# The second row's score tiles moved behind the output projection, its context products between the queries, its matrices two tiles later

## The chip, the cores and the metric

One Trainium2 chip, eight cores, one program on each, with no exchange between them. Each core works on two of the 16 batch rows. The metric is the device time of the slowest core in microseconds; 160.46 us is the median of three runs before the change. TensorE (PE in the rows) does matrix products into eight PSUM banks; VectorE (DVE), ScalarE (ACT) and GpSimd (POOL) do the rest; SyncE (SP) issues transfers. Every engine takes its instructions strictly in the order written for it, and waits on semaphores.

## The reference, cut to what matters

A decoder layer of three blocks, each followed by `layernorm(x + block(x))`: a state-space block, a cross attention of x on a context, and a gated feed-forward block. The change touches the second block, whose heart for one batch row is

```python
qh = softmax(Wq @ x, per head over its 64 channels) * SCALE
kh = softmax(Wk @ ctx, over the 512 columns)
context = einsum('bhdn,bhen->bhde', kh, Wv @ ctx)   # per head, 64 x 64
out = einsum('bhde,bhdn->bhen', context, qh)
out = Wo @ out + bo, then divided by its norm, times g * sqrt(64)
```

The keys depend on the context alone, so the kernel prepares them, for both rows, while the first block is still running. The queries need x1, the output of the first layer norm.

## The kernel before, in words

**The scan loop.** The first block's recurrence runs as 32 units (16 channel pieces by two rows). For each unit TensorE makes the drive (`drive`, two products of 512 columns), VectorE scans (L762), GpSimd multiplies the state by C (`products`, L395) and, for most pieces, adds halves (`halve`, L402), and TensorE sums the products over the states (`sum_states`, L1075). The last unit's products are VectorE's (L773). `project_out` (L1088) adds one of eight channel pieces to the block's output; the eighth ends the loop, and its semaphore `out_full` starts the layer norm.

**The keys.** A table, `KEY_PLAN`, says at which loop step each engine does a part of the key work of row j (0 or 1). Per row these are: four `key` tiles for the maxima; four `pos` tiles, the scores with the maxima taken off (three products of 512 columns each, L1121 to L1124, into the two banks of `att_ps` in turn), each followed by ScalarE's exponential into `ek` (L564); `ctx`, four products of `ek` with the context, accumulated in one bank (L1133); a copy of it, `gt` (L569); and `mat`, two tiles (L1142) that join it with the value and output weights. VectorE takes reciprocals of the sums (`rz`, L797) and ScalarE scales the matrices into `mt` (`late_mat`, L631). For row 1, `ctx` and `mat` are written out by hand behind the loop, not in the table.

**Behind the loop.** VectorE takes the statistics of the output (L847, L849), ScalarE the inverse root (L453, L455), VectorE writes x1 (L841) in two pieces. Then come eight query tiles t, four channel pieces by two rows: TensorE `queries(t)` into three banks in turn (L1224); VectorE `query_maxima`, `subtract_maxima` into a ring of four `xq` slots (L858, L864); ScalarE `exp_queries` (L601); VectorE sums and reciprocals (L870, L877); GpSimd the product `eq` (L436); TensorE the transposes `queries_by_channel` (L1235); ScalarE their copy (L607); TensorE `attention_out` with `mt` (L1249). `subtract_maxima(t)` for t of 4 or more waits for `eq(t - 4)`, the slot's last reader.

**Transfers.** GpSimd issues the up weights (`uw`) when all sums are done and the down weights (`dw`) when `out_full` is set and all 22 key tiles are made, ahead of its first `eq`:

```python
            pool.wait_ge(out_full, 1)
            pool.wait_ge(att_full, len(ATT))
            load_ffn("dw", dw, down_w)
```

SyncE waits for the same two before it loads the feed-forward scales `gs` and `ds`. `keep_busy` is a product whose result nobody reads.

Of the kernel before, what the change touches and what calls it, by code (L numbers as in the profile page):

```python
# [15 lines left out]
P = 128  # L16
B, L, H = 16, 64, 512
BC = B // CORES
KC = H // P
# [18 lines left out]
LAG, GATED_LAG, OUT_LAG, OUT_FIRST = 3, 2, 3, 20  # L38
HALVED = range(1, DUOS - 3)
VALUE, GATES = 2, 7  # L40
WARM_UP, WARM_PREP, WARM = 16, 8, 4
X1_PARTS, EQRING = [slice(0, 128), slice(128, 512)], 4
X2_HALVES = [slice(0, 256), slice(256, 512)]
LN_EPS, RMS_EPS = 1e-5, 1e-6
# [7 lines left out]
ATT = [f"{n}.{j}" for j in range(BC) for n in KEY_USES]  # L52


KEYS_ELSEWHERE = [(0, "ready"), (BC - 1, "ctx"), (BC - 1, "mat")]
READY_STEP, KEY_STEP = {1: 18}, {0: 7, 1: 20}
KEY_PLAN = {
# [15 lines left out]

def key_work(engine, step):
    return [(name, j, c) for j in range(BC) for name, c, after in KEY_PLAN[engine]
            if (j, name) not in KEYS_ELSEWHERE
            and (READY_STEP if name == "ready" else KEY_STEP)[j] + after == step]


# [9 lines left out]
def decoder(nc, x_tok, x_t, ctx, ctx_t, w_in, consts, w_x, w_dt, w_out,  # L89
            wq, wk, wv, wo, bo, gain, gate_w, up_w, down_w, gate_s, up_s, down_s, out):  # L90
    with ExitStack() as whole:
# [350 lines left out]
        def _(act):  # L442
# [7 lines left out]
            def inverse_root(to, var, eps, n):  # L450

                act.wait_ge(ln_step, 2 * n + 2)
                act.activation(to, var, ACT.Ln, bias=eps).then_inc(ln_log, 1)  # L453
                act.wait_ge(ln_log, n + 1)
                act.activation(to, to, ACT.Exp, scale=-0.5).then_inc(ln_root, 1)  # L455
# [124 lines left out]
            for s in range(UNITS):  # L580
# [12 lines left out]
                if s == GATES:  # L593
                    gates()

            inverse_root(rstd[:, :], mv[:, 1:2], eps_ln[:, :], 0)
            keys("ctx", BC - 1, 0)

            def exp_queries(t):
                act.wait_ge(q_sub, t + 1)  # L600
# [2 lines left out]
            def queries_by_channel(t):  # L603
                act.wait_ge(eq_t_full, t + 1)
                if t >= EQRING:
                    act.wait_ge(ao_full, (t - EQRING) // BC + 1)
                act.activation(eq_t[:, t % EQRING, :, :], bank[2 + t % 2][:, :].rearrange("p (c t) -> p c t", c=KC),  # L607
                               ACT.Copy).then_inc(eq_t_done, 1)
# [16 lines left out]
            def late_mat(c):  # L625
                j = BC - 1
                held, free = att_filled(act, f"mat{c}.{j}")
                act.wait_ge(rz_done, 2 * j + c + 1)
                for k in range(2):
                    for r in (0, 64):  # L630
                        ins = act.activation(mt[j][r:r + 64, 2 * c + k, :],  # L631
                                             held[r:r + 64, k * (P + 1) + r:k * (P + 1) + r + 64], ACT.Copy,
                                             scale=rz[r:r + 64, 2 * c + k:2 * c + k + 1])
                ins.then_inc(free, 1)

            for t in range(TILES + 4):
                if t == 7:
                    attention_out(0)
                if t == 9:
                    attention_out(1)  # L640
                if t >= 4:
                    queries_by_channel(t - 4)
                if t < TILES:
                    exp_queries(t)
                if 1 <= t <= 2:
                    late_mat(t - 1)
                if t == 9:
                    inverse_norm(0)
            attention_out(2)
# [38 lines left out]
        def _(dve):  # L688
# [212 lines left out]
            for t in range(TILES + 7):  # L901
                if t < TILES:
                    query_maxima(t)
                if 2 <= t < TILES + 2:
                    query_sums(t - 2)
                if t == TILES - 1:
                    invert_sums(t - 2)
                if t < TILES:
                    subtract_maxima(t)
                if t == 1:  # L910

                    for c in range(2):
                        keys("mat", BC - 1, c)
                if 2 <= t < TILES + 2 and t != TILES - 1:
                    invert_sums(t - 2)
                if t == TILES + 1:
                    last_queries()
                if t >= 10 and t % BC == 0:
                    residual_x2((t - 10) // BC)
# [59 lines left out]
        def _(pe):  # L979
# [130 lines left out]
            def keys(name, j, c):  # L1110
# [15 lines left out]
                if name == "ctx":  # L1126
                    if c == 0:
                        fill(f"ctx.{j}")
                        need(pe, f"ctx_t{j}")
                        att_read_pe(f"pos2.{j}")  # L1130
                        att_read_pe(f"pos3.{j}")
                    to = att_ps[ATT.index(f"ctx.{j}") % 2]
                    mm = pe.matmul(to[0:65, :], ctx1[j][:, c, :], ek[:, c, :], start=(c == 0), stop=(c == KC - 1))  # L1133
                    if c == KC - 1:
                        mm.then_inc(att_full, 1)
# [10 lines left out]
            def att_read_pe(name):  # L1146
                att_read(pe, name)
# [40 lines left out]
            for s in range(UNITS + LAG + OUT_LAG):  # L1188
# [22 lines left out]
                for d in range(DC):  # L1211
                    if out_step(d) == s:
                        project_out(d)
            for c in range(KC - 1):
                keys("ctx", BC - 1, c)

            def queries(t):
                c, j = t // BC, t % BC
# [50 lines left out]
            every = range(KC)  # L1269
            queries(0)  # L1270
            queries(1)
            keys("ctx", BC - 1, KC - 1)
            queries(2)
            for c in range(2):
                keys("mat", BC - 1, c)
            queries(3)
            keep_busy(1, prep_ps[:, :])
            queries(4)
            keep_busy(1, prep_ps[:, :])
            queries(5)  # L1280
            queries_by_channel(0)
            queries(6)
            queries_by_channel(1)
# [136 lines left out]
```

## Time and profile before

| | |
|---|---|
| three runs | 160.37, 160.46, 162.9 us |
| the profiled execution | 160.65 us |
| its span, slowest core (core 2) | 158.9 us |
| spans of the eight cores | 155.8 to 158.9 us |
| busy, share of span | PE 88%, DVE 65%, ACT 58%, POOL 55% |

The span is the time from a core's first to its last instruction; the 1.75 us between it and the execution's time lie around it. Rows are of core 2. Products are pipelined in the records: one's end overlaps the next one's start, so that the distance between starts is what a product costs in a dense run.

### The profile page before, as it was taken

What the parts mean: (1) busy time and instruction counts of PE and PEld (TensorE: products, weight loads), DVE (VectorE), ACT (ScalarE), POOL (GpSimd) and SP (SyncE); (2) the same over time, 40 slices, a digit from 0 to 9 for tenths busy, and PEclk for the clock granted to TensorE, in tenths of its full rate; (3) what the DMA queues carried; (4) which work ended last, traced back from release to release, by engine and by line L of the source; (5) the groups of instructions that cost most, each with busy time, mean ns of one, the idle gap of its engine ahead of it and who ended that gap; (6) DMA issues with size and microseconds to landing.
All of it is one profiled execution on the core that took longest, in us unless ns stands there. A gap on an engine that the chain in (4) does not pass through costs nothing.

```text
span 158.9 us, 3213 instructions; the slowest of 8 cores (155.8 to 158.9 us)
## 1 busy us (share of the span) xinstructions
PE 140.4 (88%) x878; PEld 107.0 (67%) x878; DVE 103.3 (65%) x205; ACT 92.4 (58%) x255; POOL 86.7 (55%) x95
## 2 busy tenths in 40 slices
PE   6969888899999459999999999999998789999950
PEld 6969777679976348658677796242376528889850
DVE  0054835698899796968999470489996443364562
ACT  3035487899999978949665400148578725145411
POOL 7960038969999999999999961106562000000000
PEclk9999999999999999999999999999999999999996
DMA  3999999258820896000000000599999700000001
GB/s 45 232 317 268 223 311 184 71 204 252 343 72 0 285 372 271 0 4 0 0 0 4 0 0 0 173 303 338 364 330 381 267 0 4 0 2 0 0 0 66
DMA packets 6640, 22.58 MB, mean 142 GB/s; under 512 B 2736, under 2 KB 3264, under 8 KB 5600
## 3 DMA queue, kind: packets, MB, share of 16 engines
q1 hardware_dynamic: 5440, 11.02, 24.4%
q0 software_dynamic: 864, 11.01, 19.7%
q10 hardware_dynamic: 320, 0.36, 1.3%
q8 instruction: 7, 0.11, 0.3%
q14 instruction: 9, 0.07, 0.1%
HBM read 22.12 MB, written 0.27 MB: 141 GB/s over the span
## 4 chain that ended last, share of the span: by engine, by line
PE 44%; DMA 15%; POOL 13%; issue 10%; DVE 8%; ACT 4%; SPq 3%; DVEq 1%; POOLq 0%; ACTq 0%
POOL prod L395 8%; DMA wk_raw<-in_wk 8%; PE bank L1075 8%; PE bank L1321 8%; PE bank L1133 5%; PE bank L1047 4%; PE bank L1088 4%; DMA c_rows<-c_t 3%; DMA c_all<-c_rows 3%; SPq L268 3%; PE bank L1344 3%; POOL eq L436 2%; POOL prod L402 1%; PE bank L1224 1%; PE bank L1124 1%
## 5 line engine op out<-in xcount | busy, mean ns | idle before, releaser
L762 DVE TENSOR_TENSOR_SCAN state<-decay,bank 128x512 f32<-128x512 f32 x32 | 38.0, 1209 | 5.0 <-POOL prod L395 2.7
L532 ACT ACTIVATE decay<-dt,per_channel 128x126 f32<-128x126 f32 x128 | 38.7, 389 | 4.1 <-DVE state L762 4.1
L395 POOL TENSOR_TENSOR prod<-state,c_all 128x512 f32<-128x512 f32 x31 | 39.6, 1303 | 1.3 <-DMA c_all<-c_rows 1.3
L1075 PEld LDWEIGHTS bank<-prod,ident 128*128 128x128 f32 x160 | 19.7, 192 | 4.5 <-issue 4.1
L1075 PE MATMUL bank<-prod,ident 128*128 128x128 f32 x160 | 20.7, 276 | 2.0 <-POOL prod L402 2.0
L1047 PE MATMUL bank<-diag_hi,du_t 128*128 128x512 f32 x32 | 16.7, 521 | 1.8 <-DVE state L762 1.4
L402 POOL TENSOR_TENSOR prod<-prod 128x512 f32<-128x512 f32 x12 | 15.9, 1323 | 1.7
L700 DVE SCALAR_TENSOR_TENSOR xs<-bank,per_channel,xs 128x126 f32<-128x126 f32 (+2 forms) x24 | 7.1, 341 | 12.5 <-ACT xs L461 11.7
L1047 PE MATMUL bank<-diag_lo,du_t 128*128 128x512 f32 x32 | 12.6, 395 | 0.0
L453 ACT ACTIVATE rstd<-mv,eps_ln 128x1 f32<-128x1 f32 x3 | 0.9, 294 | 16.7 <-DVE mv L849 11.1
L436 POOL TENSOR_TENSOR eq<-xq,qr 128x512 f32<-128x512 f32 x7 | 7.3, 1042 | 5.1 <-DVE qr L877 5.1
L1047 PEld LDWEIGHTS bank<-diag_hi,du_t 128*128 128x128 f32 x32 | 6.1, 190 | 5.2 <-issue 4.9
L985 PE MATMUL bank<-xt,win 128*128 128x128 f32 x64 | 7.6, 277 | 1.4 <-DMA win<-in_w_in 1.4
L1005 PE MATMUL bank<-xt,win 128*128 128x128 f32 x64 | 8.5, 278 | 0.0
L985 PEld LDWEIGHTS bank<-xt,win 128*128 128x128 f32 x64 | 7.3, 192 | 1.7 <-issue 1.7
L461 ACT ACTIVATE xs<-bank,per_channel 128x128 f32<-128x128 f32 x8 | 3.4, 451 | 8.5 <-DMA per_channel<-in_consts 5.7
L1088 PE MATMUL bank<-wout,y 128*128 128x512 f32 x16 | 8.2, 592 | 0.0
L1005 PEld LDWEIGHTS bank<-xt,win 128*128 128x128 f32 x64 | 7.8, 191 | 0.5 <-issue 0.2
L1224 PE MATMUL bank<-wq_rows,x 64*128 64x512 f32 x16 | 7.9, 641 | 0.0
L1133 PE MATMUL bank<-ek,ctx 128*65 128x512 f32 x16 | 7.6, 599 | 0.0
L1151 PE MATMUL bank<-ones 128*128 128x128 f32 x32 | 6.0, 375 | 1.4 <-POOL ones L318 1.4
L1047 PEld LDWEIGHTS bank<-diag_lo,du_t 128*128 128x128 f32 x32 | 6.1, 190 | 1.6 <-issue 1.4
(170 smaller groups left out, 291.4 us busy)
## 6 DMA issues: line engine op xcount, KB each, us to landing
win<-in_w_in SPq DMA_DIRECT2D x7, 512.0 KB, 13.3
gw<-in_gate_w POOLq DMA_DIRECT2D x2, 1792.0 KB, 11.3
uw<-in_up_w POOLq DMA_DIRECT2D x2, 1792.0 KB, 13.2
dw<-in_down_w POOLq DMA_DIRECT2D x2, 1792.0 KB, 17.7
wout<-in_w_out SPq DMA_DIRECT2D x1, 2048.0 KB, 9.2
c_all<-c_rows SPq DMA_DIRECT2D x1, 1024.0 KB, 4.9
gs_bc<-in_gate_s SPq DMA_DIRECT2D x1, 896.0 KB, 13.8
win<-in_w_in SPq DMA_DIRECT2D x2, 256.0 KB, 6.3
```

Of the source, the lines that this page charges most:

```text
L395: pool.tensor_tensor(prod[:, q % PRING, :, b * L:(b + 1) * L], state[:, u % SRING, :, :], c_all[:, h * GH:(h + 1) * GH, b * L:(b + 1) * L] ...
L402: pool.tensor_tensor(part[:, 0:GH // 2, :], part[:, 0:GH // 2, :], part[:, GH // 2:GH, :], ALU.add).then_inc(half_done, 1)
L436: pool.tensor_tensor(eq[:, t % 2, :].rearrange("p (h d) -> p h d", h=HEADS), xq[:, t % QRING, :].rearrange("p (h d) -> p h d", h=HEADS), q ...
L532: ins = act.activation(decay[:, q % DRING, :, n, 1:L], dt[:, d, :].rearrange("p (b l) -> p b l", b=BC)[:, :, 1:L], ACT.Exp, scale=neg_a[:, ...
L762: dve.tensor_tensor_scan(state[:, u % SRING, :, :].rearrange("p n l -> p (n l)"), decay[:, q % DRING, b, :, :].rearrange("p n l -> p (n l) ...
L985: mm = pe.matmul(projected(d), win[:, d // 2, d % 2, k, :], xt[:, k, :], start=(k == 0), stop=(k == KC - 1))
L1005: mm = pe.matmul(att_ps[h][:, c % 4 * P:(c % 4 + 1) * P], win[:, pair, c % 2, k, :], xt[:, k, :], start=(k == 0), stop=(k == KC - 1))
L1047: mm = pe.matmul(to[:, :], du_t[:, pair_slot(p), d % 2, b, :], diag[:, b, h * GH:(h + 1) * GH, :].rearrange("p n l -> p (n l)"), start=(di ...
L1075: mm = pe.matmul(to, ident[:, :], prod[:, q % PRING, n, :], start=False, stop=(h == NH - 1 and n == left - 1))
L1088: mm = pe.matmul(out_ps[:, :], y[:, d, :], wout[:, d, :], start=(d == 0), stop=(d == DC - 1))
L1133: mm = pe.matmul(to[0:65, :], ctx1[j][:, c, :], ek[:, c, :], start=(c == 0), stop=(c == KC - 1))
L1321: mm = pe.matmul(to[:, 0:w], part[:, k, :], weights[:, k, f0:f0 + w], start=(k == 0 and part is x2t_hi), stop=(k == KC - 1 and part is x2t ...
```

## The change

Row 1's four `pos` tiles leave the loop (steps 27 and 28, in which TensorE and ScalarE had them) and stand behind `project_out(7)` on TensorE, followed by four products of 128 columns that nobody reads. ScalarE takes their first two exponentials ahead of the inverse root and the other two behind it. Row 1's four `ctx` products, three of which stood there before, now stand between the queries; `gt` is copied ahead of the exponential of tile 2 in place of right behind the root. `mat` stands behind query 5 in place of query 2, VectorE's `rz` in its step 3 in place of 1, `late_mat` in ScalarE's steps 3 and 4 in place of 1 and 2. The two `keep_busy` products between the queries are gone. The transfers keep their lines and their conditions.

```diff
-WARM_UP, WARM_PREP, WARM = 16, 8, 4
+WARM_UP, WARM_PREP, WARM_SCORES, WARM = 16, 8, 4, 4
+LATE_SCORES = 0
-            if (j, name) not in KEYS_ELSEWHERE
+            if (j, name) not in KEYS_ELSEWHERE and (name != "pos" or j < BC - 1 or c < LATE_SCORES)
@@ ScalarE
+            for c in range(2):
+                keys("pos", BC - 1, c)
             inverse_root(rstd[:, :], mv[:, 1:2], eps_ln[:, :], 0)
-            keys("ctx", BC - 1, 0)
+            for c in range(2, KC):
+                keys("pos", BC - 1, c)
...
+                if t == 2:
+                    keys("ctx", BC - 1, 0)
                 if t < TILES:
                     exp_queries(t)
-                if 1 <= t <= 2:
-                    late_mat(t - 1)
+                if 3 <= t <= 4:
+                    late_mat(t - 3)
@@ VectorE
-                if t == 1:
+                if t == 3:
                     for c in range(2):
                         keys("mat", BC - 1, c)
@@ TensorE
-                        att_read_pe(f"pos2.{j}")
-                        att_read_pe(f"pos3.{j}")
+                    att_read_pe(f"pos{c}.{j}")
...
-            for c in range(KC - 1):
-                keys("ctx", BC - 1, c)
+            for c in range(LATE_SCORES, KC):
+                keys("pos", BC - 1, c)
+            for _ in range(WARM_SCORES):
+                pe.matmul(drive_ps[2][:, 0:P], ones[:, :], ones[:, :], start=True, stop=True)
...
             queries(0)
             queries(1)
-            keys("ctx", BC - 1, KC - 1)
+            keys("ctx", BC - 1, 0)
             queries(2)
+            keys("ctx", BC - 1, 1)
+            queries(3)
+            keys("ctx", BC - 1, 2)
+            keys("ctx", BC - 1, 3)
+            queries(4)
+            queries(5)
             for c in range(2):
                 keys("mat", BC - 1, c)
-            queries(3)
-            keep_busy(1, prep_ps[:, :])
-            queries(4)
-            keep_busy(1, prep_ps[:, :])
-            queries(5)
             queries_by_channel(0)
```

TensorE from the last output product to the first queries, before:

```order
L1088 MATMUL bank7<-wout,y 128x512 [waits y_done]
L1133 MATMUL bank6<-ek,ctx11 65x512 [waits att_free1,landed_ctx_t1,att_free0]
L1133 MATMUL bank6<-ek,ctx11 65x512 x2
L1224 MATMUL bank0<-wq_rows,x1 128x512 [waits landed_wq,x1_done]
L1224 MATMUL bank1<-wq_rows,x1 128x512
```

and now, from the second of the four score tiles (the first stands just ahead, with the same three products into bank6):

```order
L1127 MATMUL bank5<-wk_hi,cs1 128x512 [waits att_free0]
L1128 MATMUL bank5<-wk_lo,cs1 128x512
L1130 MATMUL bank5<-kdiag,ones_r 128x512 [waits kdiag_done]
L1127 MATMUL bank6<-wk_hi,cs1 128x512 [waits att_free1]
L1128 MATMUL bank6<-wk_lo,cs1 128x512
L1130 MATMUL bank6<-kdiag,ones_r 128x512 [waits kdiag_done]
L1127 MATMUL bank5<-wk_hi,cs1 128x512 [waits att_free0]
L1128 MATMUL bank5<-wk_lo,cs1 128x512
L1130 MATMUL bank5<-kdiag,ones_r 128x512 [waits kdiag_done]
L1222 MATMUL bank3<-ones 128x128 x4
L1231 MATMUL bank0<-wq_rows,x1 128x512 [waits landed_wq,x1_done]
L1231 MATMUL bank1<-wq_rows,x1 128x512
```

The third and fourth tile wait until ScalarE has read the first and second (`att_free`), and the queries stand behind all of it.

TensorE from the first `ctx` product among the queries to the first transposes, before:

```order
L1133 MATMUL bank6<-ek,ctx11 65x512
L1224 MATMUL bank4<-wq_rows,x1 128x512 [waits x1_done]
L1142 MATMUL bank5<-ucat,gt 128x129 [waits att_free1,ucat_done,att_free0]
L1142 MATMUL bank5<-ucat,gt 128x129
L1142 MATMUL bank6<-ucat,gt 128x129 [waits att_free1,ucat_done]
L1142 MATMUL bank6<-ucat,gt 128x129
L1224 MATMUL bank0<-wq_rows,x1 128x512 [waits q_sub]
L1256 MATMUL bank7<-x1,ones 128x512
L1224 MATMUL bank1<-wq_rows,x1 128x512 [waits q_sub]
L1256 MATMUL bank7<-x1,ones 128x512
L1224 MATMUL bank4<-wq_rows,x1 128x512 [waits q_sub]
L1235 MATMUL bank2<-ident,eq 128x128 [waits q_norm]
```

and now:

```order
L1138 MATMUL bank6<-ek,ctx11 65x512 [waits att_free1,landed_ctx_t1]
L1231 MATMUL bank4<-wq_rows,x1 128x512 [waits x1_done]
L1138 MATMUL bank6<-ek,ctx11 65x512 [waits att_free0]
L1231 MATMUL bank0<-wq_rows,x1 128x512 [waits q_sub]
L1138 MATMUL bank6<-ek,ctx11 65x512 [waits att_free1]
L1138 MATMUL bank6<-ek,ctx11 65x512 [waits att_free0]
L1231 MATMUL bank1<-wq_rows,x1 128x512 [waits q_sub]
L1231 MATMUL bank4<-wq_rows,x1 128x512 [waits q_sub]
L1147 MATMUL bank5<-ucat,gt 128x129 [waits att_free1,ucat_done,att_free0]
L1147 MATMUL bank5<-ucat,gt 128x129
L1147 MATMUL bank6<-ucat,gt 128x129 [waits att_free1,ucat_done]
L1147 MATMUL bank6<-ucat,gt 128x129
```

Queries 4 and 5, into bank1 and bank4, stand side by side now, and the matrices stand behind them.

## Rows read from the trace of the kernel before

**Rows 1.** The page's chain that ended last, share of the span by engine.
```profile
PE 44%; DMA 15%; POOL 13%; issue 10%; DVE 8%; ACT 4%; SPq 3%; DVEq 1%; POOLq 0%; ACTq 0%
```

**Rows 2.** Timeline of TensorE, the loop's end: start, length, line, tiles, count.
```profile
85.75 0.40 PE L1121 MATMUL bank<-wk_hi,cs 128*128 128x512 f32 x1
...
87.16 0.39 PE L1047 MATMUL bank<-diag_hi,du_t 128*128 128x512 f32 x1
...
93.46 1.95 PE L1075 MATMUL bank<-prod,ident 128*128 128x128 f32 x16
...
98.75 1.02 PE L1088 MATMUL bank<-wout,y 128*128 128x512 f32 x2
99.61 2.74 PE L1133 MATMUL bank<-ek,ctx 128*65 128x512 f32 x6
```

**Rows 3.** Timeline of GpSimd; in brackets idle before it and what ended it.
```profile
87.45 6.43 POOL L395 TENSOR_TENSOR prod<-state,c_all 128x512 f32<-128x512 f32 x5
...
107.18 1.06 POOL L361 DMA_DIRECT2D dw<-in_down_w  x2 [7.46 <-PE bank L1142]
108.99 1.04 POOL L436 TENSOR_TENSOR eq<-xq,qr 128x512 f32<-128x512 f32 x1 [0.75 <-DVE qr L877]
```

**Rows 4.** Timeline of ScalarE: exponentials of row 1, root, copy `gt`, one matrix tile.
```profile
86.77 1.25 ACT L564 ACTIVATE ek<-bank 128x512 f32<-128x512 f32 x2 [1.77 <-PE bank L1124]
...
100.96 0.29 ACT L453 ACTIVATE rstd<-mv,eps_ln 128x1 f32<-128x1 f32 x1 [11.08 <-DVE mv L849]
...
104.56 0.59 ACT L569 ACTIVATE gt<-bank 65x512 f32<-65x512 f32 x1 [3.01 <-PE bank L1133]
...
109.48 1.27 ACT L631 ACTIVATE mt<-bank,rz 64x64 f32<-64x64 f32 x4
```

**Rows 5.** Timeline of TensorE among the queries.
```profile
102.28 1.13 PE L1224 MATMUL bank<-wq_rows,x 64*128 64x512 f32 x4
103.34 1.07 PE L1133 MATMUL bank<-ek,ctx 128*65 128x512 f32 x2
104.34 1.12 PE L1224 MATMUL bank<-wq_rows,x 64*128 64x512 f32 x2
105.51 1.13 PE L1142 MATMUL bank<-ucat,gt 65*128 65x129 f32 x8
...
111.84 0.66 PE L1235 MATMUL bank<-ident,eq 128*128 128x128 f32 x4
```

**Rows 6.** Timeline of VectorE: x1, the query tiles, the feed-forward's first product.
```profile
101.66 1.00 DVE L841 TENSOR_SCALAR x<-bank,mv,rstd 128x128 f32<-128x128 f32 x2 [0.79 <-ACT rstd L455]
...
106.75 0.17 DVE L797 RECIPROCAL rz<-bank 128x2 f32<-128x2 f32 x1 [0.28 <-PE bank L1142]
...
110.61 0.64 DVE L858 TENSOR_REDUCE qm<-bank 128x8 f32<-128x512 f32 x1
...
111.76 0.68 DVE L864 TENSOR_TENSOR xq<-bank,qm 128x512 f32<-128x512 f32 x1
...
112.47 0.64 DVE L858 TENSOR_REDUCE qm<-bank 128x8 f32<-128x512 f32 x1
...
133.31 0.69 DVE L936 TENSOR_TENSOR gate<-bank,gs_bc 128x512 f32<-128x512 f32 x1 [1.50 <-PE bank L1321]
```

**Rows 7.** Busy time by stretch: PE, PEld, DVE, ACT, POOL (x instructions), granted clock, DMA share, GB/s.
```profile
112.00:116.00 4.00, 4.00 (x22) 1.98 (x23) 4.00 (x9) 2.36 (x5) 2.08 (x2) 1.00 1.03 368
...
153.00:154.00 1.00, 0.18 (x2) 0.00 (x0) 0.90 (x3) 0.00 (x0) 0.00 (x0) 1.00 0.00 0
...
156.00:157.00 1.00, 0.00 (x0) 0.00 (x0) 0.61 (x2) 0.00 (x0) 0.00 (x0) 0.63 0.00 0
```

**Rows 8.** Timeline of TensorE: the unread products at the start, and later ones.
```profile
1.41 6.03 PE L1151 MATMUL bank<-ones 128*128 128x128 f32 x32 [1.41 <-POOL ones L318]
...
21.71 1.95 PE L1166 MATMUL bank<-ones 128*128 128x128 f32 x16
```

**Rows 9.** The page's DMA issues: KB each, us to landing.
```profile
gs_bc<-in_gate_s SPq DMA_DIRECT2D x1, 896.0 KB, 13.8
```

## The prediction, as put down before the run

> **What bounds the kernel now.** I read the chain of waits first: TensorE has the largest share of it [rows 1]. Then the timelines from the loop's end on, engine by engine, since a chain names the engine that was busy, not how much earlier its inputs lay ready. For TensorE [rows 2] the reader is to see that it runs without a gap from the score tiles at 85.75 to the queries; for GpSimd [rows 3] that its last five products are one dense piece, 87.45 to 93.88, at 6.43 / 5 = 1.29 us each. Last, the query stage: there VectorE has no gap, 4.00 us of 4.00 in one row [rows 7], and goes from tile to tile in 112.47 - 110.61 = 1.86 us [rows 6]. TensorE reads 4.00 as well, but two of its products there are read by nobody. So TensorE bounds the loop's end, with GpSimd close behind, and VectorE the query stage.
>
> **The change part by part.** All times are on the clock of the profile before.
>
> *The loop's end.* Twelve products leave TensorE: six took 87.16 - 85.75 = 1.41 us [rows 2], so 2.8 us in all. What they delayed is the sums. The second last sum (the x16 at 93.46) needs GpSimd's fourth product of the five, done at 87.45 + 4 x 1.29 = 92.6, and about 0.1 us of hand-over. From there the rest is TensorE's own sequence, unchanged, up to the last output product. So that product can come 93.46 - 92.7 = **0.75 us** earlier and no more: GpSimd is late next. The ends for this term are 0 (GpSimd slips) and 2.8 (GpSimd does not hold it). I take 0.75, as GpSimd's row is dense. The last output product then gives way to the next at T = 99.61 - 0.75 = 98.86.
>
> *The hole of the layer norm.* Before, three `ctx` products filled it exactly, 99.61 to 102.28 [rows 2, 5]. Now the four score tiles stand there, at 0.70 us each, and they ping-pong with ScalarE over two banks. An exponential starts 86.77 - 85.75 = 1.02 us after its tile's first product, and lasts 0.63 [rows 2, 4]. Tile 0: T to T+0.70; its exponential T+1.02 to T+1.65. Tile 1: exponential T+1.72 to T+2.35. Tile 2 waits for the first exponential and a hand-over of 0.15 (TensorE's end to the copy at 104.56 [rows 4, 5] is as much): T+1.80 to T+2.50. Tile 3 follows, to T+3.20. Four unread 128-column products follow: eight such products took 1.78 us in the sums (x16 in the rows, two for one product; 1.95 less the overlap), so 0.89: T+4.09. The queries start there, at 102.95, against 102.28: **0.67 us later**, the gain of the loop spent. On ScalarE the root stands behind the second exponential: T+2.35 = 101.2 against 100.96 [rows 4]. x1's first piece came 0.7 us behind the root's start plus some 0.4 of its own length [rows 4, 6], so at T+3.5: in front of the unread products' end, and hidden by them. Without those products the queries would start at about T+3.6.
>
> *Among the queries.* Queries 0 and 1 use different halves of the rows and take 103.34 - 102.28 = 1.06 together; one query or one `ctx` product takes 1.05 and 1.00; three `ctx` in a row took 2.67, so 0.89 for one that follows another [rows 2, 5]. TensorE: 1.06 + 1.00 + 1.05 + 1.00 + 1.05 + 1.89 = 7.05, so the last `ctx` ends at 110.0. The copy `gt` ends 0.81 behind it (105.15 against 104.34 [rows 4, 5]); the matrices may follow within 0.36 (105.51 against 105.15), and I take 0.25: 111.07. Queries 4 and 5 fill this time exactly if they too run side by side, which the order of before shows for 0 and 1; else it is 112.1. The `keep_busy` products would have been worth 2.1 us of TensorE; they delayed nobody, so I count no gain for them.
>
> *What waits for the matrices.* VectorE's `rz` now stands in step 3. The second one started 106.75 - 105.51 = 1.24 us after the matrices [rows 5, 6], so 112.3, where VectorE is free at about 110.7: it idles some 1.5 us, and tile 4's subtraction could start at 112.3 + 0.1 + 1.15 + 0.1 = 113.7. That wait is overtaken by a longer one. **GpSimd waits for all 22 key tiles before it issues the down weights, and its first `eq` is queued behind.** Before, the issue started 107.18 - 105.51 = 1.67 us after the matrices and held GpSimd for 1.06; it was over at 108.24, ahead of the 108.99 at which `eq` could start, so it cost nothing [rows 3, 5]. Now: 111.07 + 1.67 = 112.74, over at 113.80, `eq(0)` 113.85 to 114.89. The subtraction of tile 4 needs that slot: 115.0 against 111.76 [rows 6]. That is **3.24 us later**, and it contains all of the above (0.75 gained, 0.67 net lost at the queries' start, and the rest by the wait). From there on VectorE is dense at 1.86 us a tile as before; nothing behind it had spare time (its wait at 133.31 is for TensorE's gate product), so the end moves by the same 3.2 us.
>
> *The transfers.* `gs` goes out at 112.4 or so in place of 106.7, and took 13.8 us [rows 9]: 126.2. Its first reader is at 133.31 [rows 6], 136.5 then. Ten microseconds cover it; were they gone, the delay would be added whole. `late_mat`'s second part, 1.27 us [rows 4], now stands behind tile 4's exponential: 115.0 + 0.7 + 0.1 + 0.63 + 1.27 = 117.7. `attention_out(0)` needs it, but stands on TensorE behind three transposes of 0.59 (0.66 less the overlap of 0.07 [rows 5]) and two queries, from 115.0 on: 118.9. So it costs nothing, as long as these five pieces cover it.
>
> *A rule against the change.* TensorE has nothing to do between the matrices' end, 112.1, and the transposes of tile 0, which need `eq(0)`: 115.0. In the trace the granted clock read 1.00 while TensorE stood idle from 153.2 on, and 0.63 on average in the stretch from 156 to 157, which is a fall to the lower level, 1.2 GHz, within it [rows 7]. The Trainium skill, *TensorE: Matmul & The Clock Gate*, section *Why this matters for your kernels*, warns against holes between bursts of products, since the clock then goes to half; the row of 156 to 157 agrees. By the sum above the clock stays at 1.00 and the time is +3.2; if it falls, the second rival below.
>
> **The sum.** +3.2 us on the profiled execution's 160.65 is 163.9; that execution lies 0.2 above the median, so **163.7 us**.
>
> **The rivals.**
>
> *The loop gives more.* If GpSimd's products do not hold the sums, the full 2.8 us of TensorE comes back in place of 0.75: 163.7 - 2.05 = 161.7. For it: the chain names TensorE [rows 1]. Against: five products in one dense piece [rows 3].
>
> *The clock falls* in the hole ahead of tile 0's transposes. Unread 128-column products took 6.03 / 32 = 0.19 us at the start and 1.95 / 16 = 0.12 at 21.7 [rows 8], 1.54 times as much. The five pieces from the transposes of tile 0 to those of tile 2 make 3.9 us (above), and would take 2.1 more; queries 6 and 7 end about 0.9 us ahead of VectorE's need for them, so 1.2 us would reach the end: 164.9. For it: the hole, and that the unread products between the queries are gone. Against: in the rows the clock stayed at 1.00 for the greater part of the idle time after 153.2.
>
> *TensorE bounds the query stage* and no wait forms (the other side, no slower). Then only its own work counts: from query 0 to the first transposes it was 111.84 - 102.28 = 9.56 [rows 5] and is 7.05 + 1.06 + 1.06 = 9.17. With the start at +0.67 that is +0.3 us: 160.8. It decides if `eq(0)` is there by 112.1, at which GpSimd would have to be free without the transfer's issue. For it: TensorE's 4.00 of 4.00 [rows 7]. Against: GpSimd's rows show it held by the matrices for 7.46 us [rows 3], and that instruction stays ahead of `eq`.
>
> **How the numbers follow.** The forecast, 163.7 with 163.0 to 164.5 as its own range (hand-overs, and a part of a query if 4 and 5 overlap badly), 58%; the clock, 164.9, 18%; the fuller loop, 161.7, 16%; TensorE's bound, 160.8, 5%; 3% for what no case holds. The range 161.6 to 165.3 leaves out the last two, and a part of the clock's and of the fuller loop's cases. 2%, about what a measurement of this kernel can tell from no change, is 3.2 us: 163.67. My forecast lies on that line, so half of it goes to either side: slower 0.29 + 0.18 = 0.48, same 0.48, faster 0.04.
>
> **What would show it.** Right: the last output product some 0.7 us earlier, with the sum waiting for GpSimd; the root later than the statistics by an exponential; a VectorE wait on the matrices of over 1 us in front of `rz`; the down weights' issue near 113 and the first `eq` straight behind it; TensorE idle for almost 3 us in front of the first transposes. Wrong: a first `eq` at its old distance from the first query; an output product 2 us earlier; queries 4 and 5 one after the other; a clock below 1.00 at 115 to 120.

## The result, and the profile after

167.40 us median (166.44 to 167.66, four runs), against 160.54 for the kernel before. The measured ratio of fast runs, those in which neither die of the chip lags, is 1.0371, interval [1.0324, 1.0418]: slower by 6.0 us (the two medians alone would give 1.043, 6.9 us). The forecast was 163.7, and its range ended at 165.3. The profiled execution took 167.17 us, its slowest span 165.5 (core 3).

All rows of the change are of core 3. Its times count from another start than those of core 2 before: the dense piece of GpSimd's products starts at 86.72 in place of 87.45 [rows 3], so **add 0.73** to compare a time of after with one of before.

The page's chain of waits, as in [rows 1]:

```profile
PE 33%; POOL 22%; issue 15%; DMA 13%; DVE 7%; ACT 3%; SPq 3%; DVEq 1%; POOLq 1%; ACTq 0%
```

GpSimd has 22% of it now, TensorE 33% in place of 44%. Timeline of TensorE, answering to [rows 2, 5] (start, length, line, operation, shape, count; in brackets the idle time before it and what ended it):

```profile
91.81 2.02 PE L1081 MATMUL bank<-prod,ident 128*128 128x128 f32 x16 [0.20 <-POOL prod L396]
...
97.28 1.02 PE L1094 MATMUL bank<-wout,y 128*128 128x512 f32 x2
...
102.34 1.13 PE L1231 MATMUL bank<-wq_rows,x 64*128 64x512 f32 x4
...
109.37 1.13 PE L1231 MATMUL bank<-wq_rows,x 64*128 64x512 f32 x4
110.54 1.13 PE L1147 MATMUL bank<-ucat,gt 65*128 65x129 f32 x8
114.48 0.63 PE L1242 MATMUL bank<-ident,eq 128*128 128x128 f32 x4 [2.81 <-POOL eq L437]
115.04 2.07 PE L1231 MATMUL bank<-wq_rows,x 64*128 64x512 f32 x2
117.04 1.11 PE L1242 MATMUL bank<-ident,eq 128*128 128x128 f32 x4
...
121.13 1.98 PE L1256 MATMUL bank<-eq_t,mt 128*64 128x128 f32 x16
123.04 1.12 PE L1242 MATMUL bank<-ident,eq 128*128 128x128 f32 x4
```

TensorE now waits for GpSimd in the loop's end, and stands idle for 2.81 us in front of the first transposes. The first transposes behind that hole still take 0.63; from then on the products take nearly twice their time: a query 2.07 where it took 1.12 [rows 5], the transposes 1.11 where they took 0.66. What ends the hole is the row behind the issue in GpSimd's timeline, as in [rows 3]:

```profile
86.72 6.35 POOL L396 TENSOR_TENSOR prod<-state,c_all 128x512 f32<-128x512 f32 x5
...
112.22 1.05 POOL L362 DMA_DIRECT2D dw<-in_down_w  x2 [13.97 <-PE bank L1147]
113.28 3.21 POOL L437 TENSOR_TENSOR eq<-xq,qr 128x512 f32<-128x512 f32 x3
```

GpSimd stood for 13.97 us (7.46 before), ended by the matrices (L1147), and its first `eq` follows the issue without a gap; the next two follow at once, so their inputs lay ready. VectorE's timeline, as in [rows 6]:

```profile
111.33 0.17 DVE L803 RECIPROCAL rz<-bank 128x2 f32<-128x2 f32 x1 [1.24 <-PE bank L1147]
111.78 0.17 DVE L803 RECIPROCAL rz<-bank 128x2 f32<-128x2 f32 x1 [0.28 <-PE bank L1147]
...
114.44 0.69 DVE L870 TENSOR_TENSOR xq<-bank,qm 128x512 f32<-128x512 f32 x1 [1.18 <-POOL eq L437]
...
120.27 0.69 DVE L864 TENSOR_REDUCE qm<-bank 128x8 f32<-128x512 f32 x1 [1.05 <-PE bank L1231]
...
125.47 0.69 DVE L876 TENSOR_REDUCE qz<-xq 128x8 f32<-128x512 f32 x1 [1.89 <-ACT xq L605]
...
135.06 0.26 DVE L928 BATCH_NORM_AGGREGATE mv<-bn 128x2 f32<-128x24 f32 x1
```

The first three rows are the forecast's waits. The next two are not: VectorE, dense there before, waits for a query, and later for ScalarE, whose exponentials stand behind copies that wait for transposes. By stretch, as in [rows 7] (busy time of PE, PEld, DVE, ACT, POOL, then granted clock, DMA share, GB/s):

```profile
112.00:114.00 2.00, 0.00 (x0) 0.00 (x0) 1.26 (x3) 0.84 (x3) 1.78 (x3) 1.00 0.40 57
114.00:116.00 2.00, 1.52 (x5) 0.92 (x6) 1.56 (x4) 0.77 (x2) 1.89 (x3) 0.76 0.99 305
116.00:118.00 2.00, 2.00 (x6) 0.71 (x4) 1.88 (x5) 1.59 (x5) 0.49 (x1) 0.50 0.95 323
...
122.00:124.00 2.00, 2.00 (x17) 1.67 (x14) 1.41 (x3) 1.04 (x3) 0.39 (x1) 0.50 0.87 218
124.00:126.00 2.00, 2.00 (x19) 1.68 (x20) 0.53 (x1) 1.53 (x3) 1.47 (x2) 0.68 1.06 338
```

The clock is 1.00 while TensorE idles, and falls to 0.50, 1.2 GHz, shortly after work is there again, with TensorE busy in all of every stretch from 116 to 124. The clock falls on all eight cores, on six of them behind the hole and on cores 4 and 6 inside it. Two distances split the loss on core 3. From the matrices' side: tile 4's subtraction, 114.44 + 0.73 = 115.17 against 111.76 [rows 6], is 3.41 us late. Behind it: from that subtraction to the norm's last step 135.06 - 114.44 = 20.62; before it was 128.45 - 111.76 = 16.69, the 128.45 from this row of the kernel before (VectorE's timeline):

```profile
128.45 0.26 DVE L922 BATCH_NORM_AGGREGATE mv<-bn 128x2 f32<-128x24 f32 x1
```

So 3.93 us more, in the part in which the clock is low. Together this is 7.3 us; core 3 is one of the four that lost most. From the first transposes to that step it is 19.15 to 19.20 us on four cores of the change, 20.45 to 20.62 on the other four, and 16.61 before: 2.5 to 4.0 us more. The first four cores read the lower clock for some 7 us, the others for some 10 (estimates, added up from stretches of 2 us).

### The profile page after: what moved, and what is told of

The parts are those of the page before. It is cut to its first block, busy times and chain, and to the rows that moved or that the text cites. A ratio compares the mean times of both kernels' runs of the same rounds, so it can differ in the third digit from the quotient of the medians.

```text
span 165.5 us, 3225 instructions; the slowest of 8 cores (161.9 to 165.5 us)
## 1 busy us (share of the span) xinstructions
PE 145.1 (88%) x882; PEld 110.8 (67%) x882; DVE 104.5 (63%) x205; ACT 92.4 (56%) x255; POOL 86.6 (52%) x95
## 4 chain that ended last, share of the span: by engine, by line
PE 33%; POOL 22%; issue 15%; DMA 13%; DVE 7%; ACT 3%; SPq 3%; DVEq 1%; POOLq 1%; ACTq 0%
POOL prod L396 18%; PE bank L1329 8%; DMA wk_raw<-in_wk 7%; PE bank L1231 5%; PE bank L1242 4%; SPq L269 3%; DMA c_rows<-c_t 3%; DMA c_all<-c_rows 3%; DVE state L768 3%; PE bank L1352 3%; PE bank L1256 2%; PE bank L1138 2%; PE bank L1081 2%; POOL prod L403 2%; PE bank L1094 1%
## 5 line engine op out<-in xcount | busy, mean ns | idle before, releaser
L1081 PEld LDWEIGHTS bank<-prod,ident 128*128 128x128 f32 x160 | 20.4, 198 | 6.1 <-issue 5.7
L1081 PE MATMUL bank<-prod,ident 128*128 128x128 f32 x160 | 21.7, 285 | 3.0 <-POOL prod L403 2.7
L565 ACT ACTIVATE ek<-bank 128x512 f32<-128x512 f32 x8 | 4.6, 593 | 15.5 <-PE bank L1130 15.2
L1242 PE MATMUL bank<-ident,eq 128*128 128x128 f32 x32 | 6.9, 355 | 2.8 <-POOL eq L437 2.8
L1242 PEld LDWEIGHTS bank<-ident,eq 128*128 128x128 f32 x32 | 4.7, 180 | 6.7 <-issue 6.7
L1231 PE MATMUL bank<-wq_rows,x 64*128 64x512 f32 x16 | 8.6, 765 | 0.0
L362 POOL DMA_DIRECT2D dw<-in_down_w x2 | 1.1, 531 | 14.0 <-PE bank L1147 14.0
```

Source lines behind the costliest of these rows:

```text
L1081: mm = pe.matmul(to, ident[:, :], prod[:, q % PRING, n, :], start=False, stop=(h == NH - 1 and n == left - 1))
L1231: pe.matmul(q_ps[t % len(q_ps)][:, :], x1[rows, c * P:(c + 1) * P], wq_rows[rows, :], start=True, stop=True).then_inc(q_full, 1)
L1242: mm = pe.transpose(bank[2 + t % 2][:, k * P:(k + 1) * P], eq[:, t % 2, k * P:(k + 1) * P], ident[:, :])
```

## The experiments

Theory A: the 3.4 us of waits are as forecast, and the hole that GpSimd's wait makes lets the clock fall, which costs the rest. Rivals: the rest is another wait or contention; or the clock falls for lack of the two unread products between the queries (theory E), not for the hole.

### The hole filled

```diff
                 keys("mat", BC - 1, c)
+            keep_busy(3, prep_ps[:, :])
             queries_by_channel(0)
```

> Three unread 512-column products (1.05 us each) stand in the hole between the matrices and the transposes of tile 0; nothing else differs from the changed kernel. Theory A (the waits cost 3.3 us as forecast, and the other 3.6 us are TensorE's clock, which fell in the hole): 163.8 us, granted clock 1.00 from 110 to 126, the transposes still waiting for GpSimd's first product. Rival B (the other 3.6 us come from the new order itself, above all ScalarE's later scaling of the matrices in front of its copies, and the clock only goes along with an idle TensorE): 167 us or more.

> The first experiment's kernel once more, for an interval. Theory A: 1.020 to 1.022 times the kernel before (3.3 us), clock 1.00 from 110 to 126. Rival B: 1.035 or more.

164.35 and 163.66 us in two of four runs the first time; the second time ratio 1.0183 [1.0115, 1.0252], median 164.4. The granted clock reads 1.00 on all cores from 106 to 128. TensorE's timeline of the second (core 1):

```profile
112.42 2.74 PE L1263 MATMUL bank<-x,ones 128*128 128x512 f32 x6
115.39 0.63 PE L1242 MATMUL bank<-ident,eq 128*128 128x128 f32 x4 [0.23 <-POOL eq L437]
115.95 1.12 PE L1231 MATMUL bank<-wq_rows,x 64*128 64x512 f32 x2
```

and VectorE's:

```profile
115.35 0.69 DVE L870 TENSOR_TENSOR xq<-bank,qm 128x512 f32<-128x512 f32 x1 [1.18 <-POOL eq L437]
...
132.06 0.26 DVE L928 BATCH_NORM_AGGREGATE mv<-bn 128x2 f32<-128x24 f32 x1
```

The wait for `eq` is the same 1.18 us, and behind it the stage takes 132.06 - 115.35 = 16.71 us, the 16.69 of before. So the waits' price stands alone here, and **the lower clock is all of the rest**: 1.0371 less 1.0183, 0.019 of 160.5 us, 3.0 us (1.7 to 4.3 if the two intervals are taken as independent). The traces say the same more sharply. From the last output product to the norm's last step it is 29.7 us on all eight cores before, 33.9 on all eight with the hole filled, and 36.4 on four and 37.7 to 37.8 on the other four in the change.

### The hole closed by its cause

GpSimd issues the down weights behind its second `eq`:

```diff
+DOWN_AT = 2
...
             pool.wait_ge(out_full, 1)
-            pool.wait_ge(att_full, len(ATT))
-            load_ffn("dw", dw, down_w)
             for t in range(TILES - 1):
+                if t == DOWN_AT:
+                    pool.wait_ge(att_full, len(ATT))
+                    load_ffn("dw", dw, down_w)
```

> The changed kernel, with GpSimd's issue of the down weights moved behind its second query product (in place of ahead of the first). Theory A: tile 4's subtraction and tile 0's transposes find GpSimd's first product ready, TensorE has no hole, the clock stays at 1.00, and what is left is the later start (0.7) and VectorE's wait for the matrices (1.2): 162.4 us. Rival B (order on ScalarE and VectorE): GpSimd's block is worth its 1.3 us at most, 166 us. Rival C (the down weights' landing becomes late): 163 or more, with TensorE waiting for them in the down projection.

Ratio 1.0101 [1.0065, 1.0136], lowest 162.41; clock 1.00 on all cores in the stage, with no unread product in it. The transposes follow the matrices without idle time (TensorE, core 3):

```profile
107.70 1.13 PE L1149 MATMUL bank<-ucat,gt 65*128 65x129 f32 x8
108.67 0.60 PE L1244 MATMUL bank<-ident,eq 128*128 128x128 f32 x4
```

GpSimd's queue made the hole, and another 1.3 us of waits with it: from the last output product to the norm's last step it is 32.6 us on all eight cores, against 33.9 with the hole filled. In the ratios this is 0.8%, with intervals that overlap. What is left is 1.0%. Rival C is out: no row of TensorE waits for the down weights.

### The unread products put back, the hole kept

```diff
             queries(3)
+            keep_busy(1, prep_ps[:, :])
             keys("ctx", BC - 1, 2)
             keys("ctx", BC - 1, 3)
             queries(4)
+            keep_busy(1, prep_ps[:, :])
```

> The changed kernel with the two unread 512-column products put back among the queries, behind queries 3 and 4; the hole ahead of the first transposes stays, since GpSimd still waits for the matrices. They delay these by up to 2.1 us. Theory A (the hole loses the clock, whatever ran before it): the clock falls on all eight cores as in the changed kernel, 167.4 + 2.1 = 169.5. Theory E (the two unread products hold it, as in the kernel before): 1.00 through the stage, 164.2 + 2.1 = 166.3. Mixed, some cores low and some not: both count.

170.73 us in one run, 1.2 over theory A's figure. Most of that is in the rows: query 5 no longer runs beside query 4, so the matrices start 11.1 us behind query 0 in place of 8.2, 2.9 later and not 2.1. TensorE (core 2), then its stretches:

```profile
112.20 1.12 PE L1263 MATMUL bank<-x,ones 128*128 128x512 f32 x2
113.25 1.12 PE L1231 MATMUL bank<-wq_rows,x 64*128 64x512 f32 x2
114.31 1.16 PE L1147 MATMUL bank<-ucat,gt 65*128 65x129 f32 x8
118.28 1.09 PE L1242 MATMUL bank<-ident,eq 128*128 128x128 f32 x4 [2.82 <-POOL eq L437]
```

```profile
114.00:116.00 2.00, 1.47 (x9) 0.97 (x8) 0.60 (x4) 0.59 (x2) 0.00 (x0) 1.00 0.00 0
116.00:118.00 2.00, 0.00 (x0) 0.00 (x0) 1.05 (x2) 0.64 (x3) 1.98 (x3) 0.69 0.40 57
118.00:120.00 2.00, 1.72 (x5) 1.21 (x6) 1.76 (x4) 0.53 (x1) 1.62 (x3) 0.50 0.94 315
```

The clock falls on all eight cores, on core 2 and six more inside the hole, on core 7 just behind it. With a hole of this length the two products ahead of it do not hold the clock: the hole decides.

### The kernel before without its unread products

```diff
             queries(3)
-            keep_busy(1, prep_ps[:, :])
             queries(4)
-            keep_busy(1, prep_ps[:, :])
             queries(5)
```

> The kernel before without its two unread 512-column products between the queries 3, 4 and 5; nothing else is touched. Its query stage then has the same kinds of products as the changed kernel, and no hole but what TensorE gains on VectorE, up to 2.1 us spread over the waits for the banks. Theory A (only the one long hole loses the clock): granted clock 1.00 through the stage, 160.3 to 160.7. Theory E (the unread full products hold the clock in this stage): the clock falls after the queries, 163 or more.

Ratio 1.0065 [1.0025, 1.0105]: between the two, and neither as I had it. In the profiled run the clock falls on four cores (2, 4, 6, 7) and holds on four, with the same rows on all up to that point. Core 4:

```profile
107.34 1.09 PE L1224 MATMUL bank<-wq_rows,x 64*128 64x512 f32 x2 [1.18 <-DVE xq L864]
108.64 0.63 PE L1235 MATMUL bank<-ident,eq 128*128 128x128 f32 x4 [0.20 <-POOL eq L436]
109.20 1.87 PE L1224 MATMUL bank<-wq_rows,x 64*128 64x512 f32 x2
```

A wait of 1.18 us for VectorE stands where the unread products were. The prediction had them as "delayed nobody", worth nothing; they hold the clock over this wait. From the first transposes to the norm's last step the four low cores take 19.2 to 20.5 us, the four others 18.3. From query 0 to that step the four others take 26.2 us, as before, so the clock is all that the low cores lost. The slowest core of this run (core 5) is one that held the clock, so that the 0.65% shows over the runs and not in this one.

### The query part alone

The score tiles stay in the loop; twelve unread 128-column products stand in the norm's hole.

```diff
-LATE_SCORES = 0
+LATE_SCORES = KC
@@ ScalarE
-            for c in range(2):
-                keys("pos", BC - 1, c)
             inverse_root(rstd[:, :], mv[:, 1:2], eps_ln[:, :], 0)
-            for c in range(2, KC):
-                keys("pos", BC - 1, c)
@@ TensorE
-            for _ in range(WARM_SCORES):
+            for _ in range(3 * WARM_SCORES):
```

> The second half of the change alone: row 1's score tiles stay in the loop as before; only the context products between the queries and the matrices two tiles later remain. In the hole of the layer norm stand twelve unread 128-column products (2.7 us, as long as the three context products of before). Theory A (the loss is in the query stage: matrices, down weights, hole, clock): the queries start as before, 0.7 earlier than in the changed kernel: 166.7 us, with the same clock fall. Rival D (the score tiles behind the output projection carry the loss): about 160.5 us.

Ratio 1.0360 [1.0291, 1.0429], median 167.1; the same hole (2.81 us, ended by `eq`), the clock at 0.50 on all cores. Nearly all of the loss is in the order among the queries; moving the score tiles, with unread products left in their place, neither gains nor loses what these times can tell. The rows do tell it: the queries start 3.63 us behind the last output product here, 5.06 in the change, where that product came 0.74 earlier; the score tiles, with the four unread products behind them, cost 0.7 us.

### The unread 128-column products

The kernel with the filled hole, without the four products ahead of query 0:

```diff
-WARM_UP, WARM_PREP, WARM_SCORES, WARM = 16, 8, 4, 4
+WARM_UP, WARM_PREP, WARM_SCORES, WARM = 16, 8, 0, 4
```

> The first experiment's kernel without the four unread products ahead of the queries. By the forecast's sum they are 0.89 us long and x1 is ready 0.4 to 0.5 us before they end: the first query starts 4.6 us behind the start of the last output product's second half plus 0.43, in place of 5.06 in the changed kernel (that is, 0.45 earlier), and the run ends 0.4 to 0.5 earlier than the first experiment, 163.3. If they cost nothing, the query start stays.

163.26 us in one run. From the last output product to query 0 it is 102.23 - 97.97 = 4.26 us (TensorE, core 0, below), against 102.34 - 97.28 = 5.06 in the change: they cost 0.80 us.

```profile
97.97 1.02 PE L1094 MATMUL bank<-wout,y 128*128 128x512 f32 x2
...
102.23 1.13 PE L1231 MATMUL bank<-wq_rows,x 64*128 64x512 f32 x4
```

### The other waits undone, on top of the moved issue

First `rz` in VectorE's step 4, and the matrix tiles in ScalarE's steps 5 and 6:

```diff
-                if 3 <= t <= 4:
-                    late_mat(t - 3)
+                if 5 <= t <= 6:
+                    late_mat(t - 5)
@@ VectorE
-                if t == 3:
+                if t == 4:
```

> As the second experiment, and besides VectorE's reciprocals of the matrices move from its step 3 to step 4 and ScalarE's scaling to steps 5 and 6. Theory A: VectorE no longer waits for the matrices; left are the later start of the queries (0.7) less the wait that the reciprocals had in step 1 (0.35): 160.9 us, clock 1.00. If the wait in step 3 was hidden by something else, it stays at the second experiment's time.

Ratio 1.0247 [1.0194, 1.0301], where a gain was expected: the matrix tiles came too late, and a second hole took the place of the first. TensorE, core 0:

```profile
114.87 0.63 PE L1244 MATMUL bank<-ident,eq 128*128 128x128 f32 x4
118.86 1.97 PE L1258 MATMUL bank<-eq_t,mt 128*64 128x128 f32 x16 [3.37 <-ACT mt L637]
```

The clock falls on all eight cores again, between 115 and 120. With both matrix tiles in step 4:

```diff
-                if 3 <= t <= 4:
-                    late_mat(t - 3)
+                if t == 4:
+                    for c in range(2):
+                        late_mat(c)
```

> As the fourth experiment, but ScalarE scales both matrices in its step 4, in front of two copies and one exponential less. Theory A', after the fourth one: moving the reciprocals off the wait is worth its 1.2 us only if attention_out does not inherit the wait for the scaled matrices. Here they are due at about 115.8 against 115.5 when it would start: no hole worth the name, clock 1.00, 161.4 us. If the late scaling was not what opened the second hole, the clock falls again and it stays at 165.

Ratio 1.0062 [1.0026, 1.0099]. And without the unread 128-column products:

> The changed kernel with three of its parts undone or moved: GpSimd's issue of the down weights behind its second eq, VectorE's rz one step later with both matrix tiles behind it, and the four unread 128-column products in the layer norm's hole left out. With those products it took 1.0062 of the kernel before; they were measured at 0.80 us in front of the queries. So 161.4 - 0.8 = 160.6 if nothing else is late and the clock stays at 1.00 (ratio 1.001). If the idle time that they filled makes the clock fall, or another wait takes their place: 161.4 or more.

Ratio 1.0032 [0.9989, 1.0076]; its interval and the one above overlap, so that the times do not show this last step as a gain. The traces do: from the last output product to the norm's last step it is 31.0 us on all eight cores, against 31.8 above on the six cores that kept the clock. Both kernels let TensorE idle for 1.17 to 1.19 us; this row is of the latter (core 0):

```profile
116.40 1.09 PE L1259 MATMUL bank<-eq_t,mt 128*64 128x128 f32 x16 [1.17 <-ACT eq_t L613]
```

Here the clock holds on all eight cores; in the kernel above it, with the same wait at the same place, it fell on two (4 and 6).

### Two score tiles late

A version meant to win: only two score tiles behind the loop, the root ahead of their exponentials, two `ctx` products side by side twice, the matrices between queries 4 and 5, the issue, the reciprocals and the matrix tiles moved as above (these three are left out of the cut).

```diff
-LATE_SCORES = 0
+LATE_SCORES = 2
@@ ScalarE
-            for c in range(2):
-                keys("pos", BC - 1, c)
             inverse_root(rstd[:, :], mv[:, 1:2], eps_ln[:, :], 0)
...
-                if t == 2:
+                if t == 3:
                     keys("ctx", BC - 1, 0)
@@ TensorE
             keys("ctx", BC - 1, 0)
-            queries(2)
             keys("ctx", BC - 1, 1)
+            queries(2)
             queries(3)
...
             queries(4)
-            queries(5)
             for c in range(2):
                 keys("mat", BC - 1, c)
+            queries(5)
```

> A version made of what the runs showed: only the third and fourth score tile stand behind the output projection, the first two stay in the loop, where TensorE waits 1.06 us for GpSimd anyhow; the root stands ahead of both late exponentials; context products behind queries 1 and 3; matrices behind query 4; reciprocals and both scalings in step 4; the down weights issued behind GpSimd's second product. Theory A: the last output product keeps its 0.7 us, the queries start 0.9 earlier than before (x1 is now what they wait for), VectorE loses no time to the matrices: 159.5 us, clock 1.00. If the loop has no room for the two tiles, 160.2; if attention_out waits for the matrices, 161 or more and a clock fall on some cores.

Ratio 1.0185 [1.0089, 1.0280]. The queries came early as expected, but the clock fell on five cores: on 2, 6 and 7 behind the wait below, on 0 and 4 behind a later one of 1.38 us, for ScalarE's copy. Cores 1, 3 and 5 had both waits and kept it. Core 7, TensorE, then the stretches:

```profile
106.82 1.12 PE L1232 MATMUL bank<-wq_rows,x 64*128 64x512 f32 x2
108.60 1.13 PE L1148 MATMUL bank<-ucat,gt 65*128 65x129 f32 x8 [0.66 <-ACT gt L572]
109.66 1.89 PE L1232 MATMUL bank<-wq_rows,x 64*128 64x512 f32 x2
```

```profile
108.00:110.00 2.00, 1.40 (x9) 1.29 (x10) 2.00 (x5) 0.84 (x2) 1.19 (x2) 0.97 1.02 423
110.00:112.00 2.00, 2.00 (x5) 0.52 (x4) 1.30 (x6) 0.00 (x0) 1.28 (x3) 0.50 0.77 140
```

The longest idle time ahead of this fall was 0.66 us. So that was filled with one unread product, and the first matrix tile put ahead of ScalarE's copy (TensorE's part):

```diff
             queries(4)
+            keep_busy(1, prep_ps[:, :])
             for c in range(2):
                 keys("mat", BC - 1, c)
```

> The kernel with two late score tiles (the run before of that design lost the clock on some cores after TensorE had stood idle for 0.66 us ahead of the matrices), now with one unread 512-column product between query 4 and the matrices, which fills that idle time, and with the first matrix tile ahead of tile 0's copy on ScalarE. Theory A (idle time of TensorE ahead of the transposes makes the clock fall, however short): it stays at 1.00, and the time is about 159.5, under the kernel before. Theory E (the stage's own products, half of the rows or of the columns of the array at a time, let it fall once unread full products are few): it falls on some cores again, and the time is 163 or more.

Ratio 0.9994 [0.9947, 1.0042]. The clock holds on all cores, as theory A has it, but this run does not part the theories: what fills the hole is itself an unread full product, and TensorE still idles for 0.77 to 0.78 us at `attention_out` on every core. The gain of 1 us is not there. ScalarE's timeline (core 3) shows the place:

```profile
111.26 1.27 ACT L635 ACTIVATE mt<-bank,rz 64x64 f32<-64x64 f32 x4 [1.30 <-DVE rz L805]
112.56 0.60 ACT L611 ACTIVATE eq_t<-bank 128x512 f32<-128x512 f32 x1
113.18 0.63 ACT L605 ACTIVATE xq<-xq 128x512 f32<-128x512 f32 x1
113.72 1.26 ACT L635 ACTIVATE mt<-bank,rz 64x64 f32<-64x64 f32 x4
115.00 0.60 ACT L611 ACTIVATE eq_t<-bank 128x512 f32<-128x512 f32 x1
```

It waits 1.30 us for `rz` and then has 2.5 us of matrix tiles among the query tiles, where before they lay ahead of them. So `rz` went ahead of tile 4's subtraction:

```diff
+                if t == 4:
+                    for c in range(2):
+                        keys("mat", BC - 1, c)
                 if t < TILES:
                     subtract_maxima(t)
-                if t == 4:
-                    for c in range(2):
-                        keys("mat", BC - 1, c)
```

> The kernel with two late score tiles and the one unread product (0.9994 of the kernel before), with VectorE's rz ahead of tile 4's subtraction in place of behind it. There the tiles ran up to 1.2 us ahead of the kernel before until ScalarE, which had waited 1.30 us for rz, took both matrix tiles (2.5 us) between the exponentials of tiles 4 and 5. Theory S (ScalarE gives the gain back): it starts on the matrices some 0.5 us earlier, is dense from there on, and the time falls by as much: about 160.0, ratio 0.996. Theory B (what follows the queries, the copies and the output's products, bounds both kernels alike): no change, ratio 0.999.

Ratio 0.9968 [0.9930, 1.0006]. ScalarE's wait is 0.70 us in place of 1.30, and the time is where theory S put it. From the last output product to the norm's last step it is 29.8 us, against 30.4 with the wait of 1.30 and 29.7 before. But the interval holds 1, so no version here is shown to beat the kernel before.

## Why the prediction was wrong

Its sum of waits was right. It was made for a clock that stays at 1.00, and the clock fell; the price and the chance set aside for that were both too small. Point by point (times of after with 0.73 added):

- *The loop gives 0.75.* Last output product 98.01 against 98.75 [rows 2]: 0.74, with TensorE waiting for GpSimd's product, as put down. The rival of a fuller loop is out.
- *Queries at 102.95.* 103.07, 0.79 later than before in place of 0.67. The products that nobody reads were in front, as forecast, but leaving them out gave 0.80, where "T+4.09" and "about T+3.6" make it 0.5: the queries could have started at T+3.4.
- *Matrices 111.07, issue 112.74, `eq(0)` 113.85, tile 4's subtraction 115.0.* 111.27, 112.95, 114.01, 115.17: each late by some 0.2, most of it from the queries' later start. `rz` waited 1.24 + 0.28 = 1.52 us (1.5). Queries 4 and 5 ran side by side. The hole is 2.81 us (2.9).
- *The sum, 163.7.* It is about the time of the kernel with the hole filled: 1.0183 of 160.46 is 163.4.
- **The step that failed** is "by the sum above the clock stays at 1.00 and the time is +3.2". The hole of 2.81 us let it fall to 0.50 on all eight cores. That was the second rival, and its price failed too. I put it at 1.2 us: 2.1 for five pieces of TensorE's work, less 0.9 of slack. It cost 3.0 us by the runs, 2.5 to 4.0 on the cores. Three terms of it were wrong. The factor of 1.54 came from products at the start [rows 8], where no stretch reads the lower clock. Behind the hole, where the stretches read 0.50, a query's start was followed by the next start after 2.00 us in place of 1.05, a set of transposes after 1.05 in place of 0.59, 1.8 to 1.9 times as much. The clock did not come back after five pieces: it stayed at 0.50 through the start of the transposes at 123.04, and the six pieces from 114.48 to there took 8.56 us, where the same six took 116.73 - 111.84 = 4.89 before. And the slack wasn't there: the 0.9 us was that of two queries against VectorE, but the transposes, too, are TensorE's, ScalarE's copies wait for them, and VectorE came to wait for queries and for ScalarE.
- *Its chance, 18%.* I held against it that the clock had stayed at 1.00 for the greater part of an idle time at the end [rows 7]. That tells how long it read 1.00 while idle, not what follows when work resumes: here too it read 1.00 through the hole on six of eight cores, and fell behind it. The Trainium skill, *TensorE: Matmul & The Clock Gate*, section *Why this matters for your kernels*, asks for no idle gaps above a certain length between bursts of products. This case's hole is a little shorter than the gaps that it warns of, and the measurement decides: 2.81 us of idle, 0.50 on all eight cores. The forecast should have been the second rival's, at 163.7 plus the 2.5 to 4.0 us.
- *`keep_busy` worth nothing.* Taking these products away from the kernel before cost 0.65% [0.25, 1.05]: on four of eight cores the clock then fell behind a wait of 1.18 us that they had filled.
- *TensorE bounds the stage, no wait forms.* Out, by the 13.97 us of GpSimd's wait. The transfers and `late_mat` cost nothing in the change, as forecast: no row of VectorE or TensorE waits for `gs` or, ahead of 121.13, for `mt` (ended at 117.62).

**Open:** what decides in a short hole. 0.66 us of idle ahead of the matrices was followed by the fall on three of eight cores, and 1.38 us, in the same kernel, on two of the other five. 0.77 to 0.78 us was followed by it on none of eight, 1.17 to 1.19 us on four, two or none, in kernels that differ in what ran before. With 2.8 us (three kernels) and 3.37 (one) every core fell. Each count is of one profiled execution. No run tells whether the kind of products, the moment, or both set it.

## What to carry to other kernels

When a change opens a hole as long as this one in TensorE's row, price the work behind the hole at half the clock, to the point where a row shows the clock back, and give that the larger chance; filling the hole with unread products is cheap and shows in one run what the clock costs. A product that nobody reads and that delays nobody may still be what holds the clock: cover the hole first, then remove it. Look for the queue that makes the hole: here a transfer's issue, which waits for the last matrix, in front of an engine's first useful work.

## What the runs showed of the hardware

The clock did not fall at a fixed distance from the hole: on core 6 of the change it fell ahead of the work's return, on core 3 behind it. It fell on some cores of one run and not on others with the same rows to two hundredths of a microsecond, after as little as 0.66 us of idle. A core with a low clock in the stage lost 0.9 to 2.3 us where its wait was 1.18 us long and 2.5 to 4.0 where it was 2.8, but 2.9 to 3.4 where it was 0.66: the loss does not follow the length of the wait.
